# Down projection as fourteen block products of a seven-product scheme, with weight sums made on the chip during earlier stages

### Which function is being tuned?

```python
xn = layernorm(x)
def attn(x):                      # 16 heads of 128, window of 512, LoRA of rank 16 on q, k, v, o
    h = rmsnorm(x) * norm_w
    Q, K, V = lora_proj(h, wq...), lora_proj(h, wk...), lora_proj(h, wv...)   # rope on Q, K
    out = softmax(Q @ K.T / sqrt(128) + mask) @ V
    return x + lora_proj(out, wo...)
def ffn(x):                       # hidden 2048, inner 8192
    x = fwht(x * SU_ug) / 64
    up, gate = x @ W_up.T * (s_up * 64), x @ W_gate.T * (s_gate * 64)
    z = fwht(silu(gate) * up * SU_dp) / 64        # Walsh-Hadamard over 8192
    return z @ W_down.T * (s_down * 64)
out = x + attn(xn) + ffn(xn)
```

### What was edited?

z splits into A and B (tiles 0 to 31 and 32 to 63) and each of them into token halves 1 and 2. The last butterfly, of A with B, is no longer made for itself. The output is made in two passes of 1,024 columns; in each, the 2x2 blocks of z (512 tokens x 4,096) and of the weights (4,096 x 512) are multiplied with seven products of 32 x 4 matmuls. Four of the seven need sums of weight blocks, which VectorE makes in place, in 64 steps of 512 KB in and 512 KB out (to `wsum`, in HBM): 20 in the attention, 44 in up and gate. On the left, VectorE makes the sums of z blocks, a half tile being 128x512 and two of them joined in one instruction where their places allow. Results come out of PSUM through ScalarE copies and VectorE sums, and are scaled; the base is added last. The stored tiles are loaded again by halves, token half 2 first. The weights of down are laid out anew in HBM, with the blocks side by side.

```diff
+FORDER = [t for j in JORDER for t in (j, 16 + j)]
+DOWN = [("p5", "p3", "p4", "p1", "p2", "p6", "p7"), ("p5", "p2", "p1", "p6", "p7", "p3", "p4")]
+RAW_BLOCK = {"p1": 0, "p3": 2, "p2": 3}
+SUM_BLOCK = {"p5": 0, "p7": 1, "p6": 2, "p4": 3}
+ASIDE = 20
...
-        for c in range(32):
-            LOADS.append(("d", c, 0))
+        for m in range(14):
+            LOADS += [("d", m, c) for c in range(4)]
...
+            name = DOWN[a // 7][a % 7]
+            rows = slice((4 * (a // 7) + b) * 128, (4 * (a // 7) + b + 1) * 128)
+            if name in RAW_BLOCK:
+                k = RAW_BLOCK[name]
+                return wdT_d[rows, k * 4096:(k + 1) * 4096]
+            return wsum_d[rows, :].rearrange("p (i b o) -> p i b o", b=4, i=8)[:, :, SUM_BLOCK[name], :]
...
+        def sum_buffer(st):
+            if st < ASIDE:
+                return st % 2, st // 2 + 1
+            return 2 + (st - ASIDE) % 3, (st - ASIDE) // 3 + 1
...
+        SUMS_IN = []
+        for n in range(29):
+            st = SUMS_IN[-1][-1] + 1 if n else ASIDE
+            SUMS_IN.append([st, st + 1] if n == 0 or n % 2 == 1 else [st])
+        SUMS_IN += [[], [], []]
...
+        def at_spots(spots):
+            if len(spots) == 1:
+                name, at = spots[0]
+                return whole[name][:, at:at + 512]
+            (name, p), (_, q) = sorted(spots)
+            d = q - p
+            if p + 2 * d <= whole[name].shape[1]:
+                return whole[name][:, p:p + 2 * d].rearrange("p (g r) -> p g r", g=2)[:, :, 0:512]
+            return whole[name][:, p + 512 - d:p + 512 + d].rearrange("p (g r) -> p g r", g=2)[:, :, d - 512:d]
...
+        def quad(k, h):
+            js = JORDER[2 * k:2 * k + 2]
+            return plan_halves(late[2 * k] + late[2 * k + 1] + [(32 + j, 48 + j) for j in js], h)
+        def first_sums(k, h):
+            return plan_halves([(j, 16 + j) for j in JORDER[2 * k:2 * k + 2]], h)
+        SUM_A2 = [first_sums(k, 1) for k in range(8)]
+        SUM_B2 = [quad(k, 1) for k in range(2)]
+        SUM_A1 = [first_sums(k, 0) for k in range(8)]
+        SUM_B2 += [quad(k, 1) for k in range(2, 8)]
+        SUM_B1 = [quad(k, 0) for k in range(8)]
...
+        RING, IN_RING = plan_tiles(ring32, a1, a2)
+        INTO_B2, IN_B2 = plan_tiles(b2, a2, b1)
+        INTO_B1, IN_B1 = plan_tiles(b1, a1, a2)
+        INTO_A1, IN_A1 = plan_tiles(a1, b1, b1)
+        INTO_A2, IN_A2 = plan_tiles(a2, b1, b1)
...
+            def store_sums(st):
+                b, use = sum_buffer(st)
+                sy.wait_ge(v_ws, 3 * st + 3)
+                sy.dma_start(out=wsum_d[(st // 8) * 128:(st // 8 + 1) * 128, (st % 8) * 2048:(st % 8 + 1) * 2048],
+                             in_=rawbuf[b]).then_inc(d_ws[b], 16)
...
-            for k in range(16):
-                if k % 2 == 0:
-                    sy.wait_ge(t_g, 7 * NG - 7 + min(k // 2 + 1, 7))
-                for q in range(2):
-                    t = 16 * q + JORDER[k]
-                    sy.dma_start(out=zplace[34 + 2 * k + q], in_=zscr_d[t * 128:(t + 1) * 128, :]).then_inc(d_rl[k], 16)
+            for k in range(32):
+                if k % 4 == 0:
+                    sy.wait_ge(t_g, 7 * NG - 7 + min(k // 4 + 1, 7))
+                h = 1 if k < 16 else 0
+                j = JORDER[k % 16]
+                half = zscr_d[j * 128:(j + 1) * 128, :].rearrange("p (q h c) -> p q h c", q=2, h=2)[:, :, h, :]
+                sy.dma_start(out=zplace[34 + k].rearrange("p (q c) -> p q c", q=2), in_=half).then_inc(d_rl[h][k % 16 // 2], 16)
...
+                if e >= 2:
+                    sy.wait_ge(v_base, e - 1)
+                tt, og, buf, name = output(e)
+                sy.dma_start(out=bbuf[e % 2], in_=base_d[tt * 128:(tt + 1) * 128, og * 512:(og + 1) * 512]).then_inc(
+                    d_base[e % 2], 16)
...
+            load_base(0)
+            load_base(1)
+            for e in range(28):
+                sy.wait_ge(v_base, e + 1)
+                store(e)
+                load_base(e + 2)
+            load_base(30)
+            load_base(31)
+            for e in range(28, 32):
...
+                if w == ("d", 0, 0):
+                    for b in range(5):
+                        gp.wait_ge(d_ws[b], 16 * SUM_USES[b])
...
-            for w in LOADS[4:]:
+            def load_tile(st):
+                b, use = sum_buffer(st)
...
+                if use > 1:
+                    gp.wait_ge(d_ws[b], 16 * (use - 1))
+                gp.dma_start(out=rawbuf[b].rearrange("p (b o) -> p b o", b=4), in_=one_tile(st)).then_inc(d_wr[b], 16)
...
+            todo = LOADS[8:]
+            for S in range(68):
+                if S >= 4 and S % 3 == 1 and S // 3 + 1 < ASIDE:
+                    load_tile(S // 3 + 1)
+                while consumed(LOADS[LNUM[todo[0]] - 4])[0] is t_pj and consumed(LOADS[LNUM[todo[0]] - 4])[1] <= 33 + S:
+                    load(todo.pop(0))
...
+            for n in range(NG):
+                load(LOADS[first + 2 * n + 3])
+                for st in SUMS_IN[n][0:1]:
+                    if st < 62:
+                        load_tile(st + 2)
+                load(LOADS[first + 2 * n + 4])
+                for st in SUMS_IN[n][1:]:
+                    if st < 62:
+                        load_tile(st + 2)
...
-            for og in range(4):
-                for j, tile in enumerate(JORDER):
-                    w = ("d", 8 * og + j // 2, 0)
...
-                        for q in range(4):
-                            mm = t.matmul(dbank[tt], zplace[ztile[16 * q + tile]][:, tt * 128:(tt + 1) * 128],
-                                          wslot(w)[:, ((j % 2) * 4 + q) * 512:((j % 2) * 4 + q + 1) * 512],
-                                          start=(j == 0 and q == 0), stop=(j == 15 and q == 3))
...
+            def left_side(m, f):
+                p, name = m // 7, DOWN[m // 7][m % 7]
+                if name == "p5":
...
+                if name == "p3" and p == 0:
+                    t.wait_ge(v_ring, IN_RING[f])
+                    return at_spots([ring32[f]])
+                if name == "p3":
+                    t.wait_ge(v_s4, IN_A1[f])
+                    return at_spots([a1[f]])
+                if name == "p4":
+                    t.wait_ge(v_a22 if p == 0 else v_b22, IN_B2[f])
+                    return at_spots([b2[f]])
+                if name == "p2":
+                    if p == 0:
+                        t.wait_ge(v_a12, IN_A1[f])
+                    return at_spots([a1[f]])
+                if name == "p1" and p == 1:
+                    t.wait_ge(v_b11, IN_A2[f])
+                    return at_spots([a2[f]])
+                if name == "p1":
+                    t.wait_ge(v_a11, IN_B1[f])
+                    return at_spots([b1[f]])
+                if name == "p6":
+                    if p == 0:
+                        t.wait_ge(v_s2, IN_B1[f])
+                    return at_spots([b1[f]])
+                if p == 0:
+                    t.wait_ge(v_s3, IN_B2[f])
+                return at_spots([b2[f]])
...
+            for m in range(14):
...
+                    t.wait_ge(a_zh, 4 * NG)
+                for c in range(4):
+                    w = ("d", m, c)
+                    wait_load(w)
+                    if m < 13 or c < 3:
+                        for f in range(8 * c, 8 * c + 8):
+                            left = left_side(m, f)
+                            for i in range(4):
+                                if m >= 2 and f == 0:
+                                    emptied(m - 2, i)
+                                mm = t.matmul(bank[i], left[:, i * 128:(i + 1) * 128],
+                                              wslot(w)[:, (f % 8) * 512:(f % 8) * 512 + 512], start=(f == 0), stop=(f == 31))
+                                if f == 31:
+                                    mm.then_inc(t_d, 1)
+                            if m == 0 and f == 8:
+                                second_transform(NG - 1, 0)
+                            if m == 0 and f == 13:
+                                second_transform(NG - 1, 1)
+                        if c < 3:
+                            mm.then_inc(t_q, 1)
...
+                    else:
+                        left = [left_side(m, f) for f in range(24, 32)]
+                        for i in range(4):
+                            for f in range(24, 32):
+                                mm = t.matmul(bank[i], left[f - 24][:, i * 128:(i + 1) * 128],
+                                              wslot(w)[:, (f % 8) * 512:(f % 8) * 512 + 512], start=False, stop=(f == 31))
                             mm.then_inc(t_d, 1)
...
+            def down_sums(st):
+                b, use = sum_buffer(st)
+                raw = rawbuf[b]
+                v.wait_ge(d_wr[b], 16 * use)
+                v.tensor_sub(raw[:, 0:1024], raw[:, 512:1536], raw[:, 0:1024]).then_inc(v_ws, 1)
+                v.wait_ge(v_ws, 3 * st + 1)
```

(191 more changed lines are left out.)

279 lines of the change are left out of this document (198 added, 81 removed).

### What did one profiled run look like?

One profiled execution on the slowest core, in us unless ns is written; L12 is line 12 of the kernel. 1 busy time (PEld: TensorE's weight loads), 2 busy tenths in 40 slices (PEclk: granted clock), 3 DMA queues, 4 the chain that ended last, 5 costly groups with the idle time before them and its releaser, 6 DMA issues.

```text
span 2094.0 us, 30014 instructions; the slowest of 8 cores (2089.7 to 2094.0 us)
## 1 busy us (share of the span) xinstructions
PE 2001.5 (96%) x9960; PEld 936.2 (45%) x9960; DVE 1078.5 (52%) x1984; ACT 707.8 (34%) x1212; POOL 81.3 (4%) x155
## 2 busy tenths in 40 slices
PE   4898999999999999999999999999999699999998
PEld 2443454454554444444444444444444244444443
DVE  5674663653644547455576657665754992010101
ACT  4563564655654431333333333333333000000000
POOL 2000000000000000000000000000000000000000
PEclk9999999999999999999999999999999799999999
DMA  9433621422326459544456446544446747465561
GB/s 248 102 74 81 121 41 18 65 41 41 56 57 151 61 112 237 101 88 88 81 116 129 88 89 129 116 81 87 89 88 123 219 81 141 96 127 99 111 131 41
DMA packets 47557, 211.74 MB, mean 101 GB/s; under 512 B 5488, under 2 KB 5872, under 8 KB 27952
## 3 DMA queue, kind: packets, MB, share of 16 engines
q0 software_dynamic: 18944, 134.75, 38.3%
q1 hardware_dynamic: 28464, 75.07, 11.7%
HBM read 315.18 MB, written 29.36 MB: 165 GB/s over the span
## 4 chain that ended last, share of the span: by engine, by line
PE 90%; DVE 4%; issue 3%; ACT 2%; DMA 1%; DVEq 0%; SPq 0%; ACTq 0%
PE sc L835 29%; PE pj L706 12%; PE sc L946 11%; PE tv L835 8%; PE pj L698 7%; PE tv L946 5%; PE pj L946 5%; PE pj L799 2%; PE tv L736 2%; PE tv L747 2%; PE pj L908 1%; PE sc L722 1%; DMA yq<-xs 1%; PE pj L711 1%; DVE yq L1057 1%
## 5 line engine op out<-in xcount | busy, mean ns | idle before, releaser
L706 PE MATMUL pj<-hreg,war 128*128 128x512 bf16 x1280 | 292.7, 382 | 0.0
L706 PEld LDWEIGHTS pj<-hreg,war 128*128 128x128 bf16 x1280 | 123.0, 98 | 138.5 <-issue 5.0
L1070 DVE CUSTOM_DVE_ANT_0 sc<-sc,mx 128x640 f32<-128x640 f32 x128 | 106.4, 832 | 137.5 <-PE sc L724 137.5
L1280 DVE TENSOR_TENSOR ao<-sc,mx 128x512 f32<-128x512 f32 x16 | 11.0, 688 | 322.3 <-PE sc L946 322.3
L835 PE MATMUL sc<-yq,war 128*128 128x512 bf16 x768 | 176.2, 379 | 0.0
L698 PE MATMUL pj<-war,hreg 128*128 128x512 bf16 x768 | 175.2, 382 | 0.5 <-DVE xq L1034 0.5
L946 PE MATMUL sc<-war,hreg 128*128 128x512 bf16 x352 | 129.9, 384 | 0.0
L1203 DVE SCALAR_TENSOR_TENSOR tmp<-sc,wu_s,ao 128x512 bf16<-128x512 f32 x96 | 71.9, 749 | 110.1 <-ACT ao L1437 64.5
L835 PE MATMUL sc<-yq,mx 128*128 128x512 bf16 x512 | 121.4, 380 | 0.0
L835 PEld LDWEIGHTS sc<-yq,war 128*128 128x128 bf16 x768 | 75.1, 98 | 90.6
L1373 ACT COPY tmp<-tv 128x640 bf16<-128x640 bf16 x128 | 88.4, 690 | 74.4 <-PE tv L736 73.2
(11 more groups left out here) (256 smaller groups left out, 3276.5 us busy)
## 6 DMA issues: line engine op xcount, KB each, us to landing
war<-wupT POOLq DMA_DIRECT2D x32, 1024.0 KB, 10.0
war<-wgT POOLq DMA_DIRECT2D x32, 1024.0 KB, 9.3
war<-wdT POOLq DMA_DIRECT2D x32, 1024.0 KB, 9.3
ao<-xs SPq DMA_DIRECT2D x8, 1024.0 KB, 12.3
war<-wqT POOLq DMA_DIRECT2D x8, 1024.0 KB, 9.8
hreg<-xs SPq DMA_DIRECT2D x8, 1024.0 KB, 9.8
war<-wkT POOLq DMA_DIRECT2D x8, 1024.0 KB, 15.8
war<-wvT POOLq DMA_DIRECT2D x8, 1024.0 KB, 9.6
```

The costliest lines, as they stand in the source:

```text
L706: t.matmul(bank, wslot(w)[:, d * 256 + (i % 2) * 128: d * 256 + (i % 2) * 128 + 128], h_at(seg, d), start=(d == 0), stop=False)
L1070: v.tensor_tensor_reduce(psc[I % 2][:, 0:640], psc[I % 2][:, 0:640], mx[:, mc:mc + 640], -1.0, BIG, ALU.add, ALU.min, smax_s[:, (I % 2) * ...
```

### How long did it take before?

| | |
|---|---|
| time, median of 3 runs (lowest to highest) | 2094.57 us (2094.05 to 2096.82) |
| the profiled execution: its time / span of the slowest core | 2095.5 us / 2094.0 us |
| PE busy | 2001.5 us (96%) |
| VectorE (DVE) busy | 1078.5 us (52%) |
| ScalarE (ACT) busy | 707.8 us (34%) |
| chain that ended last | PE 90%, DVE 4%, issue 3%, ACT 2%, DMA 1% |
| DMA, mean over the span | 101 GB/s; q0 (weights) 134.75 MB, q1 (the rest) 75.07 MB |

### What was predicted before the run?

It took the down projection to be bound by TensorE: 2,094.6 - 55 (fewer matmuls) - 12 (seam) + 4 (weight steps) + 8 (weight stalls) = about 2,039 us. It predicted 2,038 us, range 2,016 to 2,072.

### What happened to the run time?

The edit saved 1.5% of the run time.

The changed kernel took 2064.55 us where the kernel before took 2094.31 in the same comparison: a ratio of 0.9852, 95% interval 0.9833 to 0.9871, so about 30 us faster.

A forecast was written before the change was run, and what follows sets the result against it.

The forecast's parts named there:

- smaller number of matmuls in down: Down projection: 1,792 matmuls in place of 2,048 at 215 ns each, taking 55 us off the path.
- the seam before down: Gap before down: about 12 of some 20 us come back; reload, 1 MB weight loads and cold clock keep the rest.
- Making the weight sums: Attention, up and gate: 64 VectorE weight steps, about 1.4 us each by their subtractions, mostly hide; 4 us allowed.
- The real doubt: Weight supply in down: a 1 MB load every 6.9 us, fits with little room, short runs unpriced; 8 us of stalls allowed.
- The strongest way to the other side: Down: loads of sums at 9 us or more give back about 70 us; seam lost too, about 2,110 us; slower 0.09.

### Why the time came out in the range, but 27 us above the forecast

The forecast was 2,038 us, in a range of 2,016 to 2,072; the kernel took 2064.55 us, about 30 us less than before.

**The main cause of the gain is the smaller number of matmuls in down.** The forecast took 1,792 in place of 2,048, at 215 ns each, 55 us. That held. With the reload of the stored tiles left out, down lasted 397.9 us, on all eight cores within 0.2 us, against 443.4 us (core 2) before: 45.5 us less, and the 9.5 us that lack to 55 are 7.8 us of one wait and about 2 us beside it. From 1,800 us on no wait is left; the engine of the best core runs 929 matmuls in 200 us, 215 ns each.

**The main cause of the shortfall is the seam before down, and this step of the prediction failed.** It said that 12 us of the 20 us there would come back, since the first product needs one half of the tiles only, and that the reload of the stored tiles, the loads of 1 MB and a slow clock would keep the other 8. The first product did start at once (the gap went from 21.2 to 0.3 us on core 2), but TensorE then stood 14.3 us in the last quarter of the first product and 7.0 us ahead of the second, 21.3 in all, waiting for sums over reloaded tiles, and its clock was granted at 0.62 to 0.84 for the 40 us around it. Nothing of the gap was won; it moved back by about one product. The forecast named the right things and priced them far too low: with an early first product, the four loads of 1 MB for the second product go out while the reload runs. From 1,635 to 1,655 us the weight queue had 84.6% of the engines' time on core 2 and the reload 14.6%, 0.80 MB of its 8; with the reload left out the weight queue took 82.3% all the same. A reload of 256 KB took 38.85 us from issue to landing there, with the DMA share at 0.92 to 0.99 and 169 to 174 GB/s from 1,640 to 1,660 us. Cutting those four loads to 128 KB each gave 2048.07 us, 16.5 us less; leaving the reload out gave 2037.25 us, 27.3 us less. Reload packets of 2 KB in place of 1 KB gave 2057.26 us, about 7 us less, an effect that the intervals of the two comparisons leave just uncertain; the reload then moved 0.97 to 1.52 MB in those 20 us on the eight cores, in place of 0.49 to 0.94. The four loads for the second product read the weights' input, which is slow by itself in this kernel's down (see below), so loads from another tensor might have left the reload more; no run tests that.

That the run without a reload lands on the forecast of 2,038 us is luck in part. On core 2 its gap came back in full (20.9 us and not 12) and TensorE waited for no load (8 us were allowed), but 7.8 us of VectorE's chain, which the forecast did not have, 7.1 us by the end of up and gate and 5.8 us more at the end of the span stand against that.

The Trainium skill has a rule for this, on the page "DMA: Bandwidth & Descriptors", section "Queues, rings and completion order": each DMA engine takes turns between the rings that have work, one packet at a time. By that rule short reload packets get few bytes beside long ones of weights. The gain with longer reload packets agrees in direction, and so do the counts: with packets twice as long the reload moved more bytes in those 20 us by about as many packets (535 to 828 on the eight cores, before 511 to 975). That each packet the profile counts is a turn is not shown by these runs.

**A term was left out: VectorE's own chain.** TensorE waits 7.6 us in the fourth product for sums of blocks, and 7.5 us with no reload at all. VectorE is busy 17.45 of the 20 us from 1,740 us on, where these waits lie. The forecast priced VectorE's weight steps, not its work in down. A half tile of 512 columns took 425 ns where a whole one took 687, and little more than a third of the halves (130 of some 348) are joined in pairs, so halving the tiles made the butterflies dearer. That the chain would be short enough with whole tiles is argued, not shown: summing every half tile by itself cost 3 us, within the uncertainty.

**Making the weight sums was priced at 4 us.** The trace shows 5.5 us ahead of up and gate and 1.4 us within it on core 2, where VectorE waited 7.9 us in all for late tiles of the down weights and 11.3 us for late weights of up and gate. But with 56 of the 64 steps left out the kernel took 2063.94 us, the same, though up and gate began no later than 818.0 us on any core, where the latest in the changed kernel was 823.4. The two comparisons leave about 5 us either way, so 4 us is neither confirmed nor refuted.

**The real doubt was put in the wrong place.** The forecast allowed 8 us of stalls in the middle of down, for loads of 1 MB every 6.9 us with short runs. TensorE waited for no weight load there. The software queue used 4.3 us of the engines for 1 MB in place of the assumed 5.7, although more than half of its loads were sums in runs of 1 KB; reading the weights' input alone it used 6.4 (all in runs of 8 KB) and 7.2 (more than half in runs of 1 KB). From 1,800 us on, the loads took 8.2 and 9.7 us at the median from issue to landing, longer than the 6.9 us of matmuls that one load feeds, and TensorE still did not wait: with four slots the loads overlap, and the engines' time for one was below 6.9 us. At 6.4 us it waited for no weights on the slowest core, at 7.2 it did. The strongest way to the other side, short runs that make loads of 9 us or more, did not happen in the changed kernel: loads of sums landed in 7.8 us at the median, with runs of 1 KB. A loss of that kind can be had by reading all 56 loads from the weights' input: 2141.3 us with the sums' loads in runs of 1 KB, where TensorE waited 66.4 us for weights, and 2138.6 with runs of 8 KB, where it waited for VectorE (36.1 us at one place), and VectorE for the base, whose loads landed after 26.8 us.

As a sum for core 2: 55.0 fewer us of matmuls and 20.9 of the gap, less 29.3 of new waits in down (21.3 at the seam, 8.0 in the fourth product), 9.2 of slow clock and small rest there, 6.9 ahead of down and 2.5 at the end, gives 28.0 us, the difference of the spans. A test that holds the second product's loads back until the reload has landed was not made.

### What carries over to other kernels?

When a change lets a stage start earlier, the wait that it removes can come back one step later: look at which transfers then run side by side, and price the seam by the bytes of all queues in that stretch over the measured rate (170 GB/s here, where the kernel before had moved 310 in ten microseconds of its seam), and by the share that each queue gets. Splitting tiles to start sooner makes each piece dearer on VectorE (425 ns for half of a 687 ns tile), and that belongs in the sum. A doubt about supply is best priced by the tensor and the rate at which it is read, and not by the length of its runs alone; here the engines' time for a load told whether TensorE would wait for it, and the time to its landing did not.

### What did the runs show of the hardware?

Loads of 1 MB from the input of the down weights, read by all eight cores for all of down, took 6.4 us of the sixteen engines each with runs of 8 KB per row (158 GB/s at a DMA share above 0.9), and 7.2 us with more than half of them in runs of 1 KB (156 GB/s). With 32 of the 56 loads going to a tensor that each core had written itself, it was 4.3 us and 205 GB/s, though those read runs of 1 KB; the same loads, repeated from 4 MB of that tensor with 56 of the 64 weight steps left out, landed in 8.1 us. So the source tensor set the speed. Whether it is its place in memory or that cores read it at the same time stays open; no run separates the two. The Trainium skill, on the page "HBM Reference", section "Specifications (TRN2)", states about 358 GB/s for each core. The rates quoted here, measured over ten microseconds and more, are 156 to 310 GB/s and lie below it.

A reload in packets of 1 KB got little beside loads of 1 MB, most of them from that input. From 1,635 to 1,655 us the weight queue moved 2.92 MB in 84.6% of the engines' time on core 2, and 2.83 MB in 82.3% with no reload beside it, while the reload moved 0.80 MB; with the four loads of the second product cut to 128 KB each the reload's queue moved 4.33 MB in the same 20 us.

TensorE's clock was granted at 1.00 through the first 60 us of a down without reload. In the changed kernel it was granted at 0.62 in the ten microseconds after the engine stopped, and at 0.67 to 0.84 in the next thirty, with short stretches of work between waits; these are means over stretches at its two levels, 1.2 and 2.4 GHz.
